# Moving four kinds of transfer from SyncE's queue to GpSimd's in an eight-core adaLN layer (chunked attention and a gated feed-forward)

## The chip, the cores and the metric

The kernel runs on the 8 cores of one Trainium2 chip. Each core works on its own half of one batch element, and no core talks to another. The metric is the device time in microseconds (us) of the slowest core.

## The reference

One layer on x of shape (4, 4096, 1024), float32. It has two halves, each with a layer norm that is scaled and shifted by rows made from a small conditioning vector c:

```python
mod = (silu(c) @ wmod).reshape(4, 6, 1, -1)
sa, ca, ga, sb, cb, gb = ...            # ga, gb kept at least 0.25 from zero
h = layernorm(x) * (1 + ca) + sa
x = x + ga * attn(h)
h = layernorm(x) * (1 + cb) + sb
x = x + gb * ffn(h)
```

The attention has 8 heads of width 128. Queries come in chunks of 12 and see 24 keys (their own 12 and the 12 before). To each logit a relative-position term is added:

```python
matrix_ac = einsum('bnchd,bnkhd->bhnck', q_blocked, k_ctx)
matrix_bd = einsum('bnchd,phd->bhncp', q_blocked, rel_k)   # p: 25 positions
matrix_bd = _rel_shift(matrix_bd)                          # row c moves right by c
attn = softmax(tanh((matrix_ac + matrix_bd) / 50) * 50)
```

The feed-forward mixes each token with the one before it, then computes sigmoid(xr Wr) * (relu(xk Wk)^2 Wv).

## The kernel before, in words

A core has 20 groups of 108 tokens, in 5 blocks of 4 groups. The program is written out, with no loop on the chip: a small class `Sched` collects one list for each of five instruction queues (`tensor`, `vector`, `scalar`, `syncq`, `gpsq`). Each queue runs its list strictly in order, and an entry first waits for the semaphores it depends on. `syncq` is SyncE (SP in the profile), `gpsq` is GpSimd (POOL). Every transfer goes through the helper `dma` (L192), which is therefore the line of all of them; they are told apart by their tiles.

**Start.** DVE sets all buffers to zero (until 42 us). SP copies the zeroed tile `tanhd` (109 rows of 1216 float32) over the scratch tensor `mir` in device memory (L232). POOL then issues `posr`, the eight pieces of `wq`, and, through two slots `mstage`, the 96 pieces of `wmod` from which TensorE makes the modulation rows (L283). Further weights follow between them; they are converted to bf16 on their way. SP loads `wpost` and `wv2` through one slot, for DVE to scale. At the end POOL loads `wrel` through `vtm` in 16 pieces of 128 rows.

**A block.** For 4 groups: SP loads x, layer norm, transposes; then q and k for the whole block. After that, group by group:

1. v (L648), the logits against the keys and against the 25 positions (L672, L677); DVE copies them out as `dense` (L685) and `bde` (109 rows, 8 heads, 25 numbers; L689).
2. The relative shift by way of device memory. `evA` (L699) writes `bde` into `mir` with a row step of 1217 instead of 1216 numbers, so each row lands one place further right: 109 x 8 runs of 100 bytes. `evB` (L703) writes a second diagonal for 108 rows, 108 x 8 runs of 44 bytes. When both have landed, `ev_mirl` (L706) reads the whole of `mir` back into `tanhd`: 109 rows of 4864 bytes.
3. DVE adds `tanhd` to `dense` (L709); tanh, mask, exp, normalisation, transposes (L739), attention times v (L754), the output projection `wpost` (L775).
4. The residual: `ev_xc` (L785) loads the group's x again into `xc` (a third x tile, named xt in the profile). It stands behind `ev_mirl` in its queue. DVE adds it to the projection (L788, L790).
5. Layer norm, transposes, the token mixing, Wr (L847), Wk (L883), Wv (L912), and the sum `x3t` (L929), which SP stores (from the second group on).

Nothing of the next group is issued ahead of step 2 of this one, except that v and the logits of a group follow the Wv product of the one before directly.

Of the kernel before, what the change touches and what calls it, by code (L numbers as in the profile page):

```python
# [15 lines left out]
H = 8  # L16
P = 25
NT, NR, NK = 108, 109, 120
# [54 lines left out]
def build_program():  # L73
    nc = bass.Bass("TRN2", target_bir_lowering=False)

    x_in = nc.dram_tensor("x_in", [T, HID], F32, kind="ExternalInput").ap()
# [13 lines left out]
    mir = nc.dram_tensor("mir", [NR, H * WID], F32, kind="Internal").ap()  # L90
# [11 lines left out]
    xc = xt[2]  # L102
# [16 lines left out]
    tanhd = e(nc.sbuf_tensor("tanhd", [NR, H * WID], F32))  # L119
    bde = e(nc.sbuf_tensor("bde", [NR, H * P], F32))  # L120
# [61 lines left out]
    def vop(fn, deps=()):  # L182
        return sch.op("vector", fn, deps)
# [7 lines left out]
    def dma(queue, out_ap, in_ap, deps=(), sem=None):  # L191
        return sch.op(queue, lambda g: g.dma_start(out=out_ap, in_=in_ap),  # L192
                      deps, sem=sem, inc=16)
# [3 lines left out]
    for dst, src in ((smask, mask_in), (skvm, kvm_in), (sident, id_in),  # L197
# [4 lines left out]
    ev_const = vop(lambda v: (  # L202
        v.memset(epsc[:], 1e-5), v.memset(onec[:], 1.0),
        v.memset(onerow[:], 1.0), v.memset(onesrowf[:], 1.0),
        v.memset(h1fm[:], 0.0), v.memset(qfm[:], 0.0), v.memset(kfm[:], 0.0),
        v.memset(h2fm[0][:], 0.0), v.memset(h2fm[1][:], 0.0),
        v.memset(dense[:], 0.0), v.memset(tanhd[:], 0.0),
        v.memset(probsn[:], 0.0), v.memset(avsb[:], 0.0),
        v.memset(kact[:], 0.0), v.memset(xkfm[:], 0.0),
        v.memset(vtm[:], 0.0), v.memset(rtm[:], 0.0),  # L210
# [18 lines left out]
                   sem="sld")  # L229
    for _i in range(8):  # L230
        ps_busy[_i] = ev_const
    ev_mirz = dma("syncq", mir, tanhd[:], deps=[ev_const], sem="sshear")  # L232

    ev_posr = dma("gpsq", posr[:, 0:8 * P], posr_in, deps=[ev_const], sem="sw_posr")
    ev_wld = {}
# [9 lines left out]
    def mk_cfm(t):  # L245
        for j in range(8):
# [6 lines left out]
                 deps=[ev_cfm_mm])  # L253
# [19 lines left out]
    for slot_i in range(6):  # L273
        ccA, ccB = MOD_ORDER[2 * slot_i], MOD_ORDER[2 * slot_i + 1]
        ev_pair = {}
        for k, cc in enumerate((ccA, ccB)):
            evm_last = None
            for ct in range(8):
# [3 lines left out]
                          deps=[slot_consumer[sl]], sem=f"smod{sl}")  # L282
# [3 lines left out]
                    deps=[evl, ev_cfm] + ([ps_busy[7]] if ct == 0 else []))  # L286
# [4 lines left out]
                deps=[evm_last, ev_modfree])  # L291
# [3 lines left out]
        if name == "sa":  # L295
            evm = top(colize_from(modrow), deps=[ev_ready, ps_busy[7], ev_const])
            ev_safm = vop(lambda v: v.tensor_copy(out=safm[:], in_=PM[0:128, 136:144]),
                          deps=[evm])
# [3 lines left out]
        elif name == "ca":  # L302
# [4 lines left out]
                          deps=[evm])  # L307
# [3 lines left out]
        elif name == "cb":  # L311
# [4 lines left out]
                          deps=[evm])  # L316
# [11 lines left out]
        else:  # L328
# [6 lines left out]
                       deps=[ev_a])  # L335
# [6 lines left out]
                       deps=[ev_m, ev_s])  # L342
            dst = gabc if name == "ga" else gbbc
            for half in range(2):
# [3 lines left out]
                    deps=[ev_g, ps_busy[7]])  # L348
                ev_gab[(name, half)] = vop(lambda v, d=dst, hf=half: v.tensor_copy(
                    out=d[:, 512 * hf:512 * hf + 512], in_=PM[0:128, 0:512]),  # L350
                    deps=[evbm])
# [16 lines left out]
    for i, (w, gnm) in enumerate((("wpost", "ga"), ("wv2", "gb"))):  # L368
        bc = gabc if gnm == "ga" else gbbc
        for ct in range(8):  # L370
# [3 lines left out]
                                  deps=[stg_consumed[slot]], sem="sstg0")  # L374
# [3 lines left out]
                deps=[ev_stg[(w, ct)], ev_gab[(gnm, 0)], ev_gab[(gnm, 1)]])  # L378
# [7 lines left out]
                   deps=[ev_small])  # L386
# [4 lines left out]
                   deps=[ev_small])  # L391
# [9 lines left out]
                 deps=[ev_qs2, ev_const])  # L401
    ev_qs4 = vop(lambda v: v.tensor_scalar(out=tc2[:], in0=pdsc[:], scalar1=0.0,
                                           scalar2=None, op0=ALU.max),
                 deps=[ev_small, ev_qs3])
# [8 lines left out]
    for pas, heads in ((0, (0, 1, 2, 3, 4, 5)), (1, (6, 7))):  # L413
        for ct in range(8):
            evl = dma("gpsq", wrelb[:], w_in["wrel"][128 * ct:128 * ct + 128, :],
                      deps=[prev_cons], sem="sw_wrel")
# [8 lines left out]
            deps = [evl, ev_posr]  # L425
# [139 lines left out]
    ev_tanhd_free = ev_sbWk2fm  # L565
    ev_store_last = None

    for blk in range(NBLK):
        bb = blk * BT
        if blk > 0:  # L570
# [3 lines left out]
                deps=[ev_h1fm_users])  # L574
# [4 lines left out]
        for gi in range(GPB):  # L579
            g = blk * GPB + gi  # L580
            ev_xlg = dma("syncq", xt[gi % 2][0:NT, :], x_in[g * NT:(g + 1) * NT, :],
                         deps=[ev_xfree[gi % 2]], sem=f"sxl{gi % 2}")
            evln = ln(xt[gi % 2][0:NT, :], NT, xn, xn2, g,
                      deps=[ev_xlg, ev_small],
# [4 lines left out]
                         g1fm, deps=[evln, ev_halo, ev_g1fm, ev_h1fm_users])  # L589
# [4 lines left out]
        for ot in range(8):  # L594
            bank = ot % 2

            def mk_q(t, o=ot, b=bank):
# [7 lines left out]
            deps = [ev_Adone, ps_busy[bank], ev_saWqfm, ev_qk_users] + \  # L605
# [7 lines left out]
                deps=[evm, ev_qs])  # L613
            ps_busy[bank] = eve
        for ot in range(8):
# [13 lines left out]
            deps = [ps_busy[bank], ev_row["saWk"]] + \  # L629
# [10 lines left out]
        for gi in range(GPB):  # L640
            g = blk * GPB + gi
# [3 lines left out]
            def mk_v(t, gi=gi):  # L645
                for half in range(2):
# [14 lines left out]
            deps = [ps_busy[0], ps_busy[1], ev_qkdone, ev_row["saWv"],  # L661
                    ev_vtm_free] + [ev_wld[("wv", ct)] for ct in range(8)]
# [7 lines left out]
            def mk_sc(t, gi=gi):  # L670
                for h in range(H):
# [16 lines left out]
                deps=[ev_sc, ev_dense_free])  # L688
# [3 lines left out]
                                                  h=H)[:, :, NK:NK + P]),  # L692
                deps=[ev_sc, ev_bde_free])
            for b_ in (2, 3, 4, 5):
                ps_busy[b_] = ev_be
            mirf = mir.rearrange("r w -> (r w)")
            diagA = bass.AP(mirf.tensor, mirf.offset + 15,
                            [[H * WID + 1, NR], [WID, H], [1, P]])
            evA = dma("syncq", diagA, bde[:, :].rearrange("r (h p) -> r h p", h=H),  # L699
                      deps=[ev_be, ev_mir_read], sem="sshear")  # L700
            diagB = bass.AP(mirf.tensor, mirf.offset + (H * WID + 1) - 10 + 14,
                            [[H * WID + 1, NT], [WID, H], [1, P - 14]])
            evB = dma("syncq", diagB,  # L703
                      bde[0:NT, :].rearrange("r (h p) -> r h p", h=H)[:, :, 14:P],
                      deps=[ev_be, ev_mir_read], sem="sshear")
            ev_mirl = dma("syncq", tanhd[:], mir, deps=[evA, evB, ev_tanhd_free],  # L706
                          sem="smir")
            ev_bde_free = ev_mirl
            ev_add = vop(lambda v: v.tensor_tensor(out=dense[:], in0=dense[:],  # L709
# [1 line left out]
                         deps=[ev_mirl, ev_de])  # L711
# [3 lines left out]
                        deps=[ev_add])  # L715
# [3 lines left out]
                        deps=[ev_th, ev_small])  # L719

            def mk_exp(s_):
                for h in range(H):
# [6 lines left out]
            ev_tanhd_free = ev_ex  # L729
            ev_rc = vop(lambda v: v.reciprocal(out=rec[:], in_=den[:]),  # L730
                        deps=[ev_ex])
# [5 lines left out]
                deps=[ev_rc, ev_ex, ev_probsn_free])  # L737
# [5 lines left out]
                deps=[ev_nm, ps_busy[6]])  # L743
# [3 lines left out]
                                                   h=H)[:, :, 0:NR],  # L747
                in_=PT16[0:NK, :].rearrange("p (h w) -> p h w", h=H)[:, :, 0:NR]),
                deps=[ev_pt, ev_att_free])
            ps_busy[6] = ev_ae  # L750

            def mk_av(t):
                for h in range(H):
# [13 lines left out]
                                                   h=H)[:, :, 0:NT]),  # L767
                deps=[ev_avm, ev_av_free])
# [3 lines left out]
            def mk_po(t):  # L772
                for half in range(2):
                    for h in range(H):
# [7 lines left out]
            ev_pom = top(mk_po, deps=[ev_ave, ev_wpost_done, ps_busy[0],  # L782
                                      ps_busy[1]])
            ev_av_free = ev_pom
            ev_xc = dma("syncq", xc[0:NT, :], x_in[g * NT:(g + 1) * NT, :],  # L785
                        deps=[ev_xc_free], sem="sxc")
            ev_x2 = vop(lambda v: (
                v.tensor_tensor(out=x2t[0:NT, 0:512], in0=PS[0:NT, 0:512],  # L788
# [3 lines left out]
                deps=[ev_pom, ev_x2_free, ev_xc])  # L792
# [11 lines left out]
                deps=[ev_h2fm_free[par], ev_h2fm_written[1 - par]])  # L804
            evfm2 = to_fm(xn2, lambda ct, par=par: h2fm[par][:, 112 * ct + 1:
                                                             112 * ct + 1 + NT],
                          g2fm, deps=[evln2, ev_hl, ev_g2fm, ev_h2fm_free[par]])
# [9 lines left out]
                deps=[evfm2, ev_rtm_free])  # L817
# [5 lines left out]
                deps=[ev_mx1, ev_small, ev_av_free])  # L823
# [10 lines left out]
                deps=[ev_mx3])  # L834
# [9 lines left out]
            def mk_r(t, base=base):  # L844
                for half in range(2):
# [18 lines left out]
            deps = [ev_mix, ev_row["sbWr"], ev_row["corrR"], ps_busy[2],  # L864
                    ps_busy[3], ev_const] + [ev_wld[("wr", ct)] for ct in range(8)]
# [6 lines left out]
                deps=[ev_rm, ev_rtm_free])  # L872
# [5 lines left out]
            for ot in range(8):  # L878
                bank = ot % 2

                def mk_k2(t, o=ot, b=bank, base=base):
                    for ct in range(8):
# [11 lines left out]
                deps = [ev_mix, ev_sbWk2fm, ev_row["corrK2"], ev_rm,  # L894
                        ps_busy[bank]] + [ev_wld[("wk2", ct)] for ct in range(8)]
# [5 lines left out]
                    deps=[ev_k2m, ev_kact_free])  # L901
# [7 lines left out]
            def mk_wv(t):  # L909
# [18 lines left out]
                deps=[ev_wvm, ev_x3_free[g % 2], ev_sg])  # L928
            ev_x3 = vop(lambda v, x3b=x3b: v.tensor_tensor(  # L929
                out=x3b[0:NT, :], in0=x3b[0:NT, :], in1=x2t[0:NT, :], op=ALU.add),  # L930
                deps=[ev_x3m, ev_x2])
# [22 lines left out]
def _get_nc():  # L954
    global _NC_CACHE
    if _NC_CACHE is None:
        _NC_CACHE = build_program()
    return _NC_CACHE
# [67 lines left out]
```

How the kernel before makes its waits and increments, by code:

```python
            def body(eng):  # L46
                waited = {}
                for fn, deps, sem, inc in self.qs[queue]:
                    agg = {}
                    for (ds, dv, dq) in deps:
                        if dv > agg.get(ds, 0):
                            agg[ds] = dv
                    for ds, dv in agg.items():
                        if waited.get(ds, 0) < dv:
                            eng.wait_ge(sems[ds], dv)
                            waited[ds] = dv
                    inst = fn(eng)
                    inst.then_inc(sems[sem], inc)
                if queue == "syncq":
                    for (ds, dv, dq) in final_waits:
                        if waited.get(ds, 0) < dv:
                            eng.wait_ge(sems[ds], dv)
                            waited[ds] = dv
```

## Time and profile before

| | us |
|---|---|
| median of 2 runs | 2919.22 (2916.32 to 2922.11) |
| the profiled execution, its own time | 2943.85 |
| its span on the slowest core (core 4) | 2942.3 |
| spans of the eight cores | 2892.7 to 2942.3 |
| busy on core 4: TensorE matmuls / VectorE / ScalarE / GpSimd | 954.2 / 614.2 / 421.9 / 81.2 |

The span is one execution as the profiler saw it, from the first to the last instruction of a core. "Busy" counts instructions that compute, and for POOL the time in which it prepares transfers. "Landing" is the time from the issue of a transfer until its last byte is confirmed. PE is TensorE, PEld its weight load, DVE VectorE, ACT ScalarE. The granted clock is that of TensorE as a share of full speed: 1.00 is 2.4 GHz, 0.50 is 1.2 GHz. Per core, the page counts these transfers on SP: 20 + 20 of `mir<-bde`, 20 of `tanhd<-mir`, 40 loads of x, 19 stores, 16 weight pieces of 128 rows, one `mir<-tanhd` and 9 small ones; and on POOL 153, all with 128 rows.

### The profile page before, as it was taken

The page shows a single profiled execution, that of the slowest core. Times are in us where ns is not written, and L with a number is a line of the kernel's source. Part 1 is how long each engine was busy: PE and PEld are TensorE (multiplying, and loading weights), DVE is VectorE, ACT ScalarE, POOL GpSimd, SP SyncE. Part 2 cuts the span into 40 slices and gives each one's busy share as a digit, 9 for nine tenths or more (in the row PEclk, how much of TensorE's full clock was granted, in tenths as well). Part 3 has the DMA queues.
Part 4 walks back from the last instruction along what each step waited for, and adds up shares of the span by engine and source line. Part 5 has one row for each costly group of instructions (what it writes and reads, how often), then busy time and mean ns, then how long its engine had stood idle before and what let it go on. Part 6 is the DMA issues. An engine that isn't in the chain of part 4 may idle for free.

```text
span 2942.3 us, 15189 instructions; the slowest of 8 cores (2892.7 to 2942.3 us)
## 1 busy us (share of the span) xinstructions
PE 954.2 (32%) x4864; PEld 508.7 (17%) x4864; DVE 614.2 (21%) x1700; ACT 421.9 (14%) x997; POOL 81.2 (3%) x157
## 2 busy tenths in 40 slices
PE   0333105532341434223351342235413424243234
PEld 0000002211220212112220121122201212121122
DVE  4000112321122212212231122132211223122112
ACT  0000000020121201211211121120211212012012
POOL 0212200000000000000000000000000000000000
PEclk9999998755665676556575665567656656665565
DMA  2455740000000000000010000000000000000000
GB/s 50 60 70 79 136 108 13 9 13 15 18 10 15 30 15 8 14 21 17 5 31 15 21 7 14 21 31 10 6 21 20 8 14 31 15 9 13 21 19 9
DMA packets 69586, 76.74 MB, mean 26 GB/s; under 512 B 39232, under 2 KB 51520, under 8 KB 69508
## 3 DMA queue, kind: packets, MB, share of 16 engines
q0 software_dynamic: 22032, 27.32, 6.6%
q1 hardware_dynamic: 47476, 48.45, 5.9%
q8 instruction: 40, 0.66, 0.1%
q14 instruction: 38, 0.31, 0.0%
HBM read 91.63 MB, written 11.44 MB: 35 GB/s over the span
## 4 chain that ended last, share of the span: by engine, by line
DMA 36%; PE 29%; DVE 17%; ACT 10%; issue 6%; POOL 1%; DVEq 0%; SPq 0%; ACTq 0%; POOLq 0%
DMA tanhd<-mir 15%; DMA mir<-bde 11%; DMA mstage<-wmod 6%; PE PS L775 4%; PE PS L912 4%; PE PS L847 4%; PE PS L883 3%; PE PS L648 2%; PE PS L599 2%; PE PS L620 2%; ACT xn L524 2%; ACT xn L723 2%; DVE s L488 2%; DMA xt<-wpost 1%; PE PT L532 1%
## 5 line engine op out<-in xcount | busy, mean ns | idle before, releaser
L739 PE MATMUL PT<-sident,probsn 109*120 109x109 bf16 x160 | 20.4, 308 | 1019.4 <-DVE probsn L732 1019.4
L739 PEld LDWEIGHTS PT<-sident,probsn 109*120 109x120 bf16 x160 | 17.5, 215 | 1020.8 <-issue 1020.8
L709 DVE TENSOR_TENSOR dense<-dense,tanhd 109x1216 f32<-109x1216 f32 x20 | 28.5, 1425 | 784.1 <-DMA tanhd<-mir 784.1
L847 PE MATMUL PS<-sb_wr,kact 128*108 128x512 bf16 x320 | 110.3, 507 | 137.7 <-DVE xkfm L835 137.7
L532 PE MATMUL PT<-sident,xn 108*128 108x108 bf16 x320 | 35.1, 290 | 327.2 <-ACT xn L524 327.2
L713 ACT ACTIVATE tanhd<-dense 109x1216 f32<-109x1216 f32 x20 | 24.3, 1216 | 803.1 <-DVE dense L709 803.0
L883 PE MATMUL PS<-xkfm,sb_wk 128*128 128x108 bf16 x1280 | 120.8, 259 | 33.3 <-ACT mstage L898 27.8
L775 PE MATMUL PS<-sb_wpost,avsb 128*108 128x512 bf16 x320 | 117.0, 546 | 26.2 <-DVE avsb L764 26.2
L912 PE MATMUL PS<-sb_wv,kact 128*108 128x512 bf16 x320 | 112.7, 530 | 21.0 <-ACT kact L902 21.0
L283 PE MATMUL PM<-mstage,cfm 128*1 128x512 bf16 x96 | 55.7, 587 | 179.3 <-DMA mstage<-wmod 176.8
L924 DVE TENSOR_TENSOR x3t<-PS,rtm 108x512 f32<-108x512 f32 x20 | 13.8, 691 | 453.0 <-PE PS L912 453.0
L883 PEld LDWEIGHTS PS<-xkfm,sb_wk 128*128 128x128 bf16 x1280 | 90.2, 122 | 56.3 <-issue 47.2
L532 PEld LDWEIGHTS PT<-sident,xn 108*128 108x128 bf16 x320 | 27.0, 138 | 340.7 <-issue 340.7
L847 PEld LDWEIGHTS PS<-sb_wr,kact 128*108 128x108 bf16 x320 | 50.5, 170 | 188.0 <-issue 178.0
L648 PE MATMUL PS<-sb_wv,h1fm 128*120 128x512 bf16 x320 | 76.6, 382 | 4.5 <-DVE kfm L632 4.5
L599 PE MATMUL PS<-h1fm,sb_wq 128*128 128x433 bf16 x320 | 72.7, 398 | 9.0 <-DVE h1fm L537 9.0
L775 PEld LDWEIGHTS PS<-sb_wpost,avsb 128*108 128x108 bf16 x320 | 58.3, 189 | 80.3 <-issue 73.6
L912 PEld LDWEIGHTS PS<-sb_wv,kact 128*108 128x108 bf16 x320 | 56.4, 183 | 71.5 <-issue 62.9
L868 ACT ACT_TABLE_LOAD x20 | 25.7, 1283 | 297.6 <-PE PS L858 297.6
L620 PE MATMUL PS<-h1fm,sb_wk 128*128 128x444 bf16 x320 | 66.9, 352 | 0.0
L713 ACT ACT_TABLE_LOAD x5 | 6.4, 1283 | 405.6 <-DVE dense L709 405.6
L898 ACT ACTIVATE mstage<-PS,sbWk2fm 128x108 bf16<-128x108 f32 x160 | 56.3, 352 | 28.4 <-PE PS L889 23.6
(198 smaller groups left out, 1474.5 us busy)
## 6 DMA issues: line engine op xcount, KB each, us to landing
xt<-x_in SPq DMA_DIRECT2D x40, 432.0 KB
mstage<-wmod POOLq DMA_DIRECT2D x96, 128.0 KB, 3.0
tanhd<-mir SPq DMA_DIRECT2D x20, 517.8 KB
out<-x3t SPq DMA_DIRECT2D x19, 432.0 KB
xt<-wpost SPq DMA_DIRECT2D x8, 512.0 KB, 5.1
sb_wk<-wk POOLq DMA_DIRECT2D x16, 256.0 KB, 13.5
vtm<-wrel POOLq DMA_DIRECT2D x16, 256.0 KB, 4.0
xt<-wv SPq DMA_DIRECT2D x8, 512.0 KB, 3.6
```

What stands on the lines that cost most here:

```text
L488: ev1 = vop(lambda v: v.tensor_reduce(out=s1[0:n_rows, :], in_=x_ap, axis=AX.X, op=ALU.add), deps=list(deps) + [prev])
L524: ev6 = sop(lambda s_: s_.activation(out=xn_out[0:n_rows, :], in_=x_ap, func=AF.Identity, bias=negmrm[0:n_rows, 0:1], scale=rstdm[0:n_rows ...
L532: evt = top(lambda t: [nc.tensor.transpose(out=PT16[:, 112 * ct:112 * ct + NT], in_=xn_ap[0:NT, 128 * ct:128 * ct + 128], identity=sident[ ...
L599: mm = nc.tensor.matmul(out=PS[0:128, 512 * b:512 * b + 433], lhsT=wsb["wq"][:, 1024 * ct + 128 * o: 1024 * ct + 128 * o + 128], rhs=h1fm[ ...
L620: nc.tensor.matmul(out=PS[0:128, 512 * b:512 * b + 444], lhsT=wsb["wk"][:, 1024 * ct + 128 * o: 1024 * ct + 128 * o + 128], rhs=h1fm[:, HS ...
L648: nc.tensor.matmul(out=PS[0:NK, 512 * half:512 * half + 512], lhsT=h1fm[:, HS * ct + 4 + NT * gi: HS * ct + 4 + NT * gi + NK], rhs=wsb["wv ...
L723: ins = s_.activation(out=probs[0:NR, 120 * h:120 * h + 120], in_=tanhd[:].rearrange("r (h w) -> r h w", h=H)[:, h, 16:136], func=AF.Exp, ...
L775: mm = nc.tensor.matmul(out=PS[0:NT, 512 * half:512 * half + 512], lhsT=avsb[:, 112 * h:112 * h + NT], rhs=wsb["wpost"][:, 1024 * h + 512 ...
L847: nc.tensor.matmul(out=PS[0:NT, 1024 + 512 * half:1024 + 512 * half + 512], lhsT=xrfm[:, 112 * ct:112 * ct + NT], rhs=wsb["wr"][:, 1024 * ...
L883: nc.tensor.matmul(out=PS[0:128, 512 * b:512 * b + NT], lhsT=wsb["wk2"][:, 1024 * ct + 128 * o: 1024 * ct + 128 * o + 128], rhs=xkfm[:, 11 ...
L898: ev_rl = sop(lambda s_, o=ot, b=bank: s_.activation(out=krelu[:, 0:NT], in_=PS[0:128, 512 * b:512 * b + NT], func=AF.Relu, scale=1.0, bia ...
L912: mm = nc.tensor.matmul(out=PS[0:NT, 1024 + 512 * half:1024 + 512 * half + 512], lhsT=kact[:, 112 * ct:112 * ct + NT], rhs=wsb["wv2"][:, 1 ...
```

## The change

Four kinds of transfer go to POOL's queue instead of SP's: the zeroing of `mir`, both diagonal writes, the read-back, and the second load of x. Dependencies, semaphores, sizes and layouts stay.

```diff
-    ev_mirz = dma("syncq", mir, tanhd[:], deps=[ev_const], sem="sshear")
+    ev_mirz = dma("gpsq", mir, tanhd[:], deps=[ev_const], sem="sshear")
...
-            evA = dma("syncq", diagA, bde[:, :].rearrange("r (h p) -> r h p", h=H),
+            evA = dma("gpsq", diagA, bde[:, :].rearrange("r (h p) -> r h p", h=H),
                       deps=[ev_be, ev_mir_read], sem="sshear")
...
-            evB = dma("syncq", diagB,
+            evB = dma("gpsq", diagB,
                       bde[0:NT, :].rearrange("r (h p) -> r h p", h=H)[:, :, 14:P],
                       deps=[ev_be, ev_mir_read], sem="sshear")
-            ev_mirl = dma("syncq", tanhd[:], mir, deps=[evA, evB, ev_tanhd_free],
+            ev_mirl = dma("gpsq", tanhd[:], mir, deps=[evA, evB, ev_tanhd_free],
                           sem="smir")
...
-            ev_xc = dma("syncq", xc[0:NT, :], x_in[g * NT:(g + 1) * NT, :],
+            ev_xc = dma("gpsq", xc[0:NT, :], x_in[g * NT:(g + 1) * NT, :],
                         deps=[ev_xc_free], sem="sxc")
```

SP's queue before, from the load of x of the first block into its third group; `mir<-bde` with 109 rows is `evA`, with 108 rows `evB`, and the single `xt<-x_in` behind `tanhd<-mir` is the second load of x:

```order
L192 DMA xt<-x_in 108x1024 [waits sem_scalar] x2
L192 DMA mir<-bde 109x8x25 [waits sem_vector,sem_sshear]
L192 DMA mir<-bde 108x8x11
L192 DMA tanhd<-mir 109x1216 [waits sem_sshear]
L192 DMA xt<-x_in 108x1024
L192 DMA mir<-bde 109x8x25 [waits sem_vector]
L192 DMA mir<-bde 108x8x11
L192 DMA tanhd<-mir 109x1216 [waits sem_sshear,sem_scalar]
L192 DMA xt<-x_in 108x1024
L192 DMA out<-x3t 108x1024 [waits sem_vector]
```

The same stretch of SP's queue now:

```order
L192 DMA xt<-x_in 108x1024 [waits sem_scalar] x2
L192 DMA out<-x3t 108x1024 [waits sem_vector] x3
L192 DMA xt<-x_in 108x1024 [waits sem_scalar] x4
L192 DMA out<-x3t 108x1024 [waits sem_vector] x4
L192 DMA xt<-x_in 108x1024 [waits sem_scalar] x4
```

The stores and loads of x keep their order; the four transfers of each group are gone from between them.

POOL's queue now, its beginning; the first row is the zeroing of `mir`, and the rest of these rows stood there before:

```order
L192 DMA mir<-tanhd 109x1216 [waits sem_vector]
L192 DMA probsn<-posr 128x200
L192 DMA sb_wq<-wq 128x1024 x8
L192 DMA mstage<-wmod 128x512 x2
L192 DMA mstage<-wmod 128x512 [waits sem_tensor] x30
```

The zeroing now stands ahead of everything that POOL issues.

POOL's queue now, from its last weights into the second group:

```order
L192 DMA vtm<-wrel 128x1024 [waits sem_tensor] x15
L192 DMA mir<-bde 109x8x25 [waits sem_vector,sem_sshear]
L192 DMA mir<-bde 108x8x11
L192 DMA tanhd<-mir 109x1216 [waits sem_sshear]
L192 DMA xt<-x_in 108x1024
L192 DMA mir<-bde 109x8x25 [waits sem_vector]
L192 DMA mir<-bde 108x8x11
L192 DMA tanhd<-mir 109x1216 [waits sem_sshear,sem_scalar]
L192 DMA xt<-x_in 108x1024
```

Before, this queue ended with `vtm<-wrel`; now 80 transfers follow, four for each group, in the order that they had on SP. The lists of TensorE, VectorE and ScalarE are the same in both kernels.

## Rows read from the trace of the kernel before

**Rows 1.** The page's first line, and the chain that ended last by line.

```profile
span 2942.3 us, 15189 instructions; the slowest of 8 cores (2892.7 to 2942.3 us)
...
by line: DMA tanhd<-mir 15.5%; DMA mir<-bde 10.7%; DMA mstage<-wmod 6.0%; issue 5.6%; PE PS L775 4.0%; PE PS L912 3.8%; PE PS L847 3.7%; PE PS L883 2.9%; PE PS L648 2.5%; PE PS L599 2.5%; PE PS L620 2.2%; ACT xn L524 1.7%; ACT xn L723 1.6%;
```

**Rows 2.** Pieces of that chain: start us, us, what.

```profile
570.16 0.28 DVE bde L689
570.57 0.24 SPq L192
...
570.86 15.15 DMA mir<-bde
586.08 22.62 DMA tanhd<-mir
...
608.86 1.44 DVE dense L709
...
628.73 0.69 DVE x2t L788
...
1546.86 16.81 DMA mir<-bde
...
2361.30 23.98 DMA tanhd<-mir
```

**Rows 3.** Waits: engine, line, for what: total us, times, longest.

```profile
DVE dense L709 <- DMA tanhd<-mir: 784.1, 20, 40.6
```

**Rows 4.** SP's issues in the first group's shift: start us, us.

```profile
570.57 12.04 SPq L192 DMA_DIRECT2D mir<-bde  x2
586.08 0.23 SPq L192 DMA_DIRECT2D tanhd<-mir  x1
```

**Rows 5.** DMA queues (packets, MB, share of 16 engines) and issues.

```profile
q0 software_dynamic: 22032, 27.32, 6.6%
q1 hardware_dynamic: 47476, 48.45, 5.9%
...
tanhd<-mir SPq DMA_DIRECT2D x20, 517.8 KB
...
mir<-bde SPq DMA_DIRECT2D x20, 85.2 KB
mir<-bde SPq DMA_DIRECT2D x20, 37.1 KB
```

**Rows 6.** Stretches: busy time by engine, granted clock, DMA share, GB/s.

```profile
core 4: us, PE busy (x) PEld busy (x) DVE busy (x) ACT busy (x) POOL busy (x), PEclk, DMA share, GB/s
570.50:586.00 15.50, 0.00 (x0) 0.00 (x0) 0.00 (x0) 0.00 (x0) 0.00 (x0) 0.55 0.12 8
...
600.00:608.00 8.00, 0.00 (x0) 0.00 (x0) 0.00 (x0) 0.00 (x0) 0.00 (x0) 0.50 0.06 27
...
66.00:77.00 11.00, 0.00 (x0) 0.00 (x0) 0.00 (x0) 0.00 (x0) 0.00 (x0) 1.00 0.07 20
```

**Rows 7.** POOL's issues by shape: busy us, mean ns of one.

```profile
L192 POOL DMA_DIRECT2D mstage<-wmod x96 | 51.0, 534 | 205.5 <-PE PM L283 202.9 <-issue 2.0
```

**Rows 8.** The chain: landings of transfers that POOL issued, and one of SP.

```profile
48.24 30.86 DMA mstage<-wmod
...
80.36 2.82 DMA mstage<-wmod
...
97.15 2.91 DMA mstage<-wmod
...
146.81 13.36 DMA mstage<-wmod
...
417.81 3.67 DMA vtm<-wrel
...
983.36 6.12 DMA xt<-x_in
```

**Rows 9.** The stretch of the first group behind the shift; columns as in rows 6.

```profile
608.80:668.00 59.20, 29.22 (x157) 17.08 (x157) 16.84 (x54) 17.36 (x44) 0.00 (x0) 0.65 0.00 1
```

## The prediction

> **What bounds the kernel now.** I read the page's first line and the chain that ended last, first. Two transfers head it: the read-back of `mir` with 15.5% of the span and the diagonal writes with 10.7% [rows 1]. Of 2942.3 us that is 456.1 and 314.8 us, so 22.8 and 15.7 us in each of 20 groups, 38.5 together. The pieces in order of time show the pattern: DVE's copy `bde`, then 15.15 us of `mir<-bde`, 22.62 us of `tanhd<-mir`, then DVE's add; the longest of the 20 are 16.81 and 23.98 us [rows 2]. The waits say the same: DVE's L709 waits 784.1 us in 20 times for the read-back [rows 3]. In this stretch PE, DVE, ACT and POOL do nothing at all [rows 6], so whatever these transfers gain or lose goes to the end of the program, one to one.
>
> Why are they slow? While the rest of the read-back runs, the 16 DMA engines are busy 0.06 of their time, moving 27 GB/s; 1/16 is 0.0625 [rows 6]. So one engine of 16 carries it: 517.8 KB in 22.8 us is 23 GB/s. The packet count supports this. All 153 POOL transfers have 128 rows, and 153 x (128 + 16) is 22032, the count of the software queue exactly: one packet a row, and one completion packet for each of 16 engines. SP's count of 47476 comes out exactly when a transfer of 109 rows has one completion packet, one of 108 rows has 12 and one of 128 rows 16: 20 x 873 + 20 x 876 + 21 x 110 + 59 x 120 + 16 x 144 + 802 for the nine small ones. With 16 for each of the 43 transfers of 109 rows it would be 645 more [rows 5]. So 109, a prime, puts everything on one engine. The first diagonal write has 872 runs on it, and SP needs 12.04 us to issue the pair, because this one engine takes them no faster [rows 4]. The DMA share of 0.12 there fits one full engine and some short work of the others [rows 6].
>
> The Trainium skill ("DMA: Bandwidth & Descriptors", section "Why a DMA increments its semaphore by 16 and not by 1") states this rule: the number of engines is the largest divisor, up to 16, of the outer dimensions. By that, the trace agrees for 109 and 108 rows. The same section names an exception: the software path gives some direct copies 16 engines, with the rows divided and rounded up. No row here shows it, since every software transfer of this trace has 128 rows.
>
> **The change, part by part.**
>
> Which queue issues a transfer decides who writes its descriptors, and so, possibly, over how many engines its rows go. That is the question here; the bytes stay. I take as likeliest that POOL spreads 109 rows over 16 engines, 7 a piece.
>
> *Read-back.* 7 x 4864 bytes is 34 KB an engine. The nearest row is `vtm<-wrel`, also issued by POOL, with 8 x 4096 bytes read an engine: 3.67 us to landing [rows 8]. With POOL's issue of 0.53 us [rows 7] and a semaphore hop of 0.3 us that is 4.5 us. The bounds: below, 3.35 us, the smaller `wmod` pieces' landing of 2.82 us [rows 8] plus the issue; above, if spread, 6.12 us, the load of x [rows 8]; and 23.1 us if it stays on one engine (22.8 plus POOL's issue of 0.53 instead of 0.23 us [rows 4, 7]). Saved at 4.5: 18.3 us a group.
>
> *The diagonal writes.* No row shows POOL writing so many descriptors. It needs 0.534 us for 144 packets, 3.7 ns each [rows 7]. The first write has 872 runs and 16 completions, the second 864 and 16: 3.3 + 3.3 us. The landing after that: 2.9 us as the small transfers have [rows 8], and 0.9 us for the last 55 packets of one engine at 16 ns (15.15 us for the 946 packets that the one engine has now [rows 2]). With a hop of 0.3 us it is 10.7 us against 15.7, so 5.0 us a group. The bounds are far apart. Below, 4.0 us: two issues at 0.53 us and the landing of 2.9, if the count costs POOL nothing. Above: 0.53 us may be nine steps of 59 ns in which 16 descriptors are written at once, and if a layout of 109 rows and three dimensions needs a step for each descriptor, 1768 of them would take 104 us. I take 3.7 ns, the only measured rate on this queue.
>
> *Second load of x.* It moves behind the read-back on POOL as it stood on SP, lands beside idle engines, and is wanted by DVE's L788 only at 628.73 us, after the projection, 20 us behind the landing at 608.7 [rows 2]. Its cost is nothing while it lands within that time; 6.12 us for such a load [rows 8] leave ample cover. With the cover gone it would cost its landing, 4 to 6 us.
>
> *Waits and what is behind them.* POOL's waits for both diagonal writes hold up only the read-back and the load of x, which waited behind the same on SP. SP's stores and loads of x lose these waits but each still stands behind the store of the group before, so no load of x starts earlier. Nothing gained, nothing lost.
>
> *Zeroing of `mir`.* It is 109 rows too. In the start the first piece of `wmod` lands only 30.86 us after its issue, while the next such case, behind eight pieces of `wk`, takes 13.36 us [rows 8]. From 66 to 77 us the DMA share is 0.07 at 20 GB/s, one engine again [rows 6]: the zeroing and that engine's share of the weights. The chain goes through this wait. Spread, its 518 KB cost each engine about 1.5 us, and the landing falls to some 17 us; POOL's 0.53 us for issuing it ahead of all else is included. Saved: 13 us, once. The bounds are a loss of 1 us (one engine, plus the issue) and a gain of 17.
>
> *The clock.* Behind the shift, TensorE is busy 29.2 us at a mean granted clock of 0.65 [rows 9], having fallen from full speed to 0.55 and 0.50 in the idle stretch [rows 6]. A wait of 15 us would still let it fall, so I put in nothing. At 1.00 throughout the 29.2 us would be 19.0, so at most 10 us a group might be gained, and at 0.60 2.4 us be lost.
>
> **The sum.** 20 x (18.3 + 5.0) is 466, with the zeroing 479 us. Against the profiled execution's 2943.85 that gives 2465 us. The runs shown have their median 24.6 us lower, at 2919.2, and the forecast for such runs is 2440 us. Within 2% of 2919, or 58 us, counts as no change.
>
> **The rivals.**
>
> *A: only the read-back (and the zeroing) spreads, the diagonals don't gain or get dearer.* Three dimensions with runs of 100 and 44 bytes are another layout than rows of 4864 bytes, and 1768 descriptors are many. For it: SP's own issue took 12.04 us for the pair [rows 4]. Against it: POOL's rate of 3.7 ns [rows 7]. At 15.7 us as now, the saving is 20 x 18.3 + 13 = 379 us, giving 2540. At 11 ns a descriptor (19.4 us to write them, 23.5 in all) it is 2540 + 156 = 2696, and at 15 ns 2838.
>
> *B: the change does not do what it could: the same division by 109.* Then each transfer has one engine as before, only POOL's issue is 0.3 us longer, three times a group: 2919 + 18 + 1, or 2938 us. For it: SP's packet counts show such a division at work [rows 5]. Against it: the descriptors come from another generator, whose only sizes here are multiples of 16.
>
> The Trainium skill ("DMA: Bandwidth & Descriptors", "SWDGE vs HWDGE vs iDMA" and "Issuing engine by pattern") speaks against the change: plain loads and stores belong on SP, whose descriptors come from hardware; first byte after about 0.6 us, against 1 us from GpSimd. By its figures alone the estimate is 2 x 0.4 us more in a group, 16 us in all. No run here has shown the two side by side yet.
>
> *C: POOL becomes the bound, and it is slower than before.* The place is the writing of the 1768 descriptors while all else waits. Even with the read-back spread, the group loses once that takes longer than 15.7 + 18.3 - 4.1 = 29.9 us, or 17 ns a descriptor. At 25 ns it is 44.2 + 4.1 = 48.3 us against 15.7: 32.6 - 18.3 = 14.3 us a group more, 2919 + 286 - 13 = 3192 us. For it: up to 59 ns cannot be excluded from the rows; against it: the 3.7 ns that all 153 transfers keep.
>
> **Chances.** Forecast 0.52, A 0.28, B 0.10, C 0.10. Faster by over 2% therefore 0.80, within 2% 0.10, slower 0.10. The range goes from 2330 (diagonals near their lower bound, 134 us less than taken, or 5 us a group from the clock) up to 2860, which takes in A to 15 ns a descriptor and leaves out B and C. The forecast's own range is 2330 to 2520.
>
> **What would show it.** Right, if the profile after has `tanhd<-mir` at 4 to 6 us in the chain, a software queue with 20 x (109 + 16) packets for it, POOL rows for the diagonals of about 3.3 us each, and a first `wmod` landing below 20 us. The step on spreading is wrong if the stretch of the read-back keeps a DMA share near 0.06. The step on POOL's rate is wrong if its rows for `mir<-bde` are over 6 us each; beyond 15 us each, rival C holds. If the chain shows `xt<-x_in` before L788, the cover of the second load was misjudged. If the waits shrink as said and the time does not follow, the clock row behind the shift must tell why.

## The result, and the profile after

The changed kernel takes 2763.4 us (median of 11 runs, 2759.6 to 2768.1), the kernel before 2934.0 us in 10 runs (2914.7 to 2953.4) on the same chips. The ratio is 0.943, 95% interval 0.941 to 0.946: 5.7% faster. Forecast were 2440 us out of 2919, which is 16.4%. The direction came true, and the time lies in the range, but the size was off by a factor of three. The median of the ten runs before lies 15 us above that of the first two, so ratios are the safer measure in all that follows. Executions that take over 1.5% longer than the fastest of their kernel are left out of the ratios, which concerns only two of the four executions of the kernel with 112 rows on SP (2416 and 2417 us).

The page of the changed kernel: its first line, its queues, POOL's time for the diagonal writes, and DVE's wait for the read-back:

```profile
span 2761.2 us, 15201 instructions; the slowest of 8 cores (2732.3 to 2761.2 us)
...
q0 software_dynamic: 35600, 50.88, 17.1%
q1 hardware_dynamic: 7786, 25.96, 2.9%
...
L192 POOL DMA_DIRECT2D mir<-bde x40 | 136.8, 3424 | 1746.4 <-DVE bde L689 1625.2 <-issue 121.2
...
L709 DVE TENSOR_TENSOR dense<-dense,tanhd 109x1216 f32<-109x1216 f32 x20 | 28.5, 1425 | 609.6 <-DMA tanhd<-mir 609.6
```

Against [rows 5] the hardware queue has lost 39690 packets, exactly those of the four moved kinds (20 x 873 + 20 x 876 + 21 x 110 + 20 x 120), while the software queue has only 13568 more. Yet its packets took 17.1% of the 16 engines' time in place of 6.6% [rows 5]. Few packets and much time: the reason comes below.

The chain of the changed kernel, by line and then its pieces in the shift of the second group (start us, us, what):

```profile
by line: DMA mir<-bde 12.8%; issue 6.9%; DMA mstage<-wmod 6.2%; PE PS L775 4.4%; POOL mir L192 4.2%; PE PS L912 4.1%; PE PS L847 4.0%; DMA tanhd<-mir 3.7%; PE PS L883 3.0%; PE PS L648 2.6%; PE PS L599 2.6%; PE PS L620 2.3%; ACT xn L524 1.8%
...
655.36 0.28 DVE bde L689
655.69 0.82 issue
656.50 5.82 POOL mir L192
662.32 17.63 DMA mir<-bde
...
680.06 0.51 issue
680.57 5.21 DMA tanhd<-mir
...
685.94 1.44 DVE dense L709
```

Read against [rows 1, 2]: the read-back fell from 15.5% to 3.7% of the span, from 22.6 us to 5.2 us. The diagonal writes went the other way. They were 15.15 us in one piece, and are now 5.82 us in which POOL writes descriptors (the new entry "POOL mir") and 17.63 us of transfer. From the end of `bde` to the start of L709 it was 38.4 us before and is 30.3 us now. That is 8.1 us a group between these two groups, 162 us in all; over all 20 groups DVE's wait for the read-back fell from 784.1 us [rows 3] to 609.6, 8.7 us a group.

Three stretches of the first group's shift in the changed kernel; the columns are those of [rows 6]: busy time by engine, granted clock, DMA share, GB/s.

```profile
561.00:566.70 5.70, 0.00 (x0) 0.00 (x0) 0.00 (x0) 0.00 (x0) 5.70 (x2) 0.50 0.00 0
568.00:578.00 10.00, 0.00 (x0) 0.00 (x0) 0.00 (x0) 0.00 (x0) 0.00 (x0) 0.50 0.83 9
585.30:588.00 2.70, 0.00 (x0) 0.00 (x0) 0.00 (x0) 0.00 (x0) 1.15 (x2) 0.50 0.49 160
```

While POOL writes the first diagonal's descriptors no DMA engine does anything. Then the 16 engines are 0.83 busy, but move only 9 GB/s, about what one engine moved before at a share of 0.12. The third row holds the start of the read-back and of the load of x behind it: 160 GB/s, where the read-back had 27 [rows 6].

The packet counts explain the second row. They come out exactly if POOL gives all 16 engines the same number of descriptors, and fills up with descriptors of 4 bytes ("fillings" from here on) where an engine has no data. The first diagonal write is 872 runs of one engine in 22 packets of up to 41 runs, and 22 packets of filling on each of the 15 others: (22 + 1) x 16 = 368. The second has 72 runs on each of 12 engines, in 2 packets: 48. The plain copies have 7 rows on an engine: 128. So 153 x 144 + 21 x 128 + 20 x 128 + 20 x 368 + 20 x 48 = 35600, the page's count. The trace's records of single packets agree by size: 420 packets of 4100 bytes, which is 41 runs of 100 in each of 21 packets a group, and 6300 packets of 164 bytes, which is 41 x 4, in 21 packets a group on 15 engines.

The start: the first piece of `wmod` now lands after 16.78 us in place of 30.86 [rows 8].

```profile
44.14 4.16 POOL sb_wq L192 x8
48.30 16.78 DMA mstage<-wmod
```

### The profile page after: what moved, and what is told of

Read it like the earlier page. It is cut to its first block, busy times and chain, and to the rows that moved or that the text cites. A ratio compares the mean times of both kernels' runs of the same rounds, so it can differ in the third digit from the quotient of the medians.

```text
span 2761.2 us, 15201 instructions; the slowest of 8 cores (2732.3 to 2761.2 us)
## 1 busy us (share of the span) xinstructions
PE 952.1 (34%) x4864; PEld 508.0 (18%) x4864; DVE 614.7 (22%) x1700; ACT 421.6 (15%) x997; POOL 241.9 (9%) x238
## 3 DMA queue, kind: packets, MB, share of 16 engines
q0 software_dynamic: 35600, 50.88, 17.1%
## 4 chain that ended last, share of the span: by engine, by line
PE 31%; DMA 27%; DVE 19%; ACT 10%; issue 7%; POOL 5%; DVEq 1%; ACTq 0%; POOLq 0%; SPq 0%
DMA mir<-bde 13%; DMA mstage<-wmod 6%; PE PS L775 4%; POOL mir L192 4%; PE PS L912 4%; PE PS L847 4%; DMA tanhd<-mir 4%; PE PS L883 3%; PE PS L648 3%; PE PS L599 3%; PE PS L620 2%; ACT xn L524 2%; ACT xn L723 2%; DVE s L488 2%; DMA xt<-wpost 1%
## 5 line engine op out<-in xcount | busy, mean ns | idle before, releaser
L192 POOL DMA_DIRECT2D mir<-bde x40 | 136.8, 3424 | 1746.4 <-DVE bde L689 1625.2
L709 DVE TENSOR_TENSOR dense<-dense,tanhd 109x1216 f32<-109x1216 f32 x20 | 28.5, 1425 | 609.6 <-DMA tanhd<-mir 609.6
L924 DVE TENSOR_TENSOR x3t<-PS,rtm 108x512 f32<-108x512 f32 x20 | 13.8, 692 | 455.1 <-PE PS L912 455.1
L192 POOL DMA_DIRECT2D mstage<-wmod x96 | 51.0, 533 | 197.7 <-PE PM L283 193.6
```

## The experiments

Two theories stood against each other, with side branches. **D, division:** what a transfer costs is set by the engines that its rows can be divided over. A plain copy of 109 rows gets 16 engines on POOL and one on SP; the three-dimensional write of 109 rows gets one on either. On POOL, moreover (part **S**), the engines begin only when all descriptors of a transfer are written. **N, number:** a transfer costs by its number of runs, wherever they go. All ratios are to the kernel before on the same chip.

### Only the read-back on POOL

```diff
-            ev_mirl = dma("syncq", tanhd[:], mir, deps=[evA, evB, ev_tanhd_free],
+            ev_mirl = dma("gpsq", tanhd[:], mir, deps=[evA, evB, ev_tanhd_free],
```

> Only the read-back (ev_mirl) goes to POOL; the two diagonal writes, the zeroing and the second load of x stay on SP. Theory D (division of rows: a plain copy of 109 rows is spread over 16 engines by POOL and sits on one when SP issues it; the three-dimensional write of 109 rows sits on one engine on either queue): the read-back falls from 22.8 us to the 5.8 us of the changed kernel (issue and landing), the writes stay at 15.7 us, so 20 x 17.0 = 340 us less, ratio near 0.884, better than the whole change (0.943). Rival N (number of runs: what a transfer costs on POOL goes by how many runs it has, wherever they go): the same for this run, since the read-back has few runs. Rival O (the read-back got short because the writes ahead of it are POOL's too): it stays above 15 us here, ratio above 0.95.

Measured: 0.890 (0.887 to 0.893), 2619 us. Two pieces of its chain:

```profile
566.71 15.50 DMA mir<-bde
582.84 4.94 DMA tanhd<-mir
```

One line of the change, alone, gives twice what the whole gives. O falls: the read-back is short behind SP's writes too. Its software queue has 24592 packets, 2560 more than before, 128 for each read-back: 7 rows on each of 16 engines, three fillings, 16 completions.

### Only the first diagonal write on POOL

```diff
-            evA = dma("syncq", diagA, bde[:, :].rearrange("r (h p) -> r h p", h=H),
-                      deps=[ev_be, ev_mir_read], sem="sshear")
+            evA = dma("gpsq", diagA, bde[:, :].rearrange("r (h p) -> r h p", h=H),
+                      deps=[ev_be, ev_mir_read], sem="sshA")
```

> Only the first diagonal write (ev A, 109 x 8 runs) goes to POOL, with a semaphore of its own; everything else stays on SP. Theory D, with its second part S (on POOL the engines begin only when all descriptors of the transfer are written): the first write takes 5.8 us of POOL's time, then some 17.5 us on one engine, with the semaphore hops 24 us in place of 15.7, so 20 x 8.3 = 166 us more, ratio near 1.057. Rival N (1736 runs share the loss of the changed kernel by their number): this write has half of the runs, so half of the 8.7 us a group, 87 us more, ratio 1.03.

Measured: 1.055 (1.051 to 1.059), 3103 us. D's figure was 1.057. The chain, and then the DMA row (40 slices of 1 us), a queue and an issue from 560 to 600 us:

```profile
569.59 23.72 DMA mir<-bde
593.43 22.26 DMA tanhd<-mir
```

```profile
DMA  0000000410000000878878888875300000000000
...
q0 software_dynamic: 368, 0.14, 25.4%
...
mir<-bde POOLq DMA_DIRECT2D x1, 85.2 KB, 23.7
```

Here one transfer is alone on POOL: 368 packets, the number worked out above. The DMA row shows nothing from 569.6 to 576, while POOL writes (to 575.4) and just after, then about 0.8 of all engines busy for 12 us. The engine with the data is not done then. In the packet records it works off 13 packets of 41 runs in 12.2 us (576.2 to 588.4) while the fillings go through the others, and the last eight in 3.7 us (to 592.1); the landing is at 593.3. Moving the first write alone loses 156 us, most of the 174 that the changed kernel loses on both writes (20 x 8.7 us), so N, which gave it half, falls.

### The first diagonal write cut at row 96, all on POOL

```diff
-            evA = dma("gpsq", diagA, bde[:, :].rearrange("r (h p) -> r h p", h=H),
-                      deps=[ev_be, ev_mir_read], sem="sshear")
+            evA0 = dma("gpsq", diagA0, bde3[0:96],
+                       deps=[ev_be, ev_mir_read], sem="sshear")
+            evA = dma("gpsq", diagA1, bde3[96:NR],
+                      deps=[ev_be, ev_mir_read], sem="sshear")
```

> The changed kernel with the first diagonal write cut into rows 0 to 95 and rows 96 to 108; same runs, same bytes, one transfer more, all on POOL. Theory D: 96 rows go over 16 engines with 48 runs each, 13 rows over 13 with 8 each. POOL's time for the three writes is 0.8 + 0.5 + 1.0 us, one engine then has 48 + 8 + 72 runs, 2 to 3 us, and the landing; 6 to 7 us in place of 24.4, so 350 us less than the changed kernel, ratio to before near 0.82. Rival N: the same 1736 runs, so no gain, ratio 0.943 or a little more.

Measured: 0.823 (0.819 to 0.827), 2419 us. POOL's issues (start us, us) and the chain in the second group:

```profile
635.70 2.39 POOL L192 DMA_DIRECT2D mir<-bde  x3 [68.87 <-DVE bde L689]
644.18 0.59 POOL L192 DMA_DIRECT2D tanhd<-mir  x1 [6.09 <-DMA mir<-bde]
```

```profile
635.70 1.40 POOL mir L192 x2
637.10 6.47 DMA mir<-bde
...
644.18 4.82 DMA tanhd<-mir
```

The same runs and bytes, in one transfer more, land in 7.9 us in place of 23.5. POOL's time also fell, from 6.84 us for two writes (136.8 us in 20 groups) to 2.39 for three. This fits a POOL that writes one descriptor for each of 16 engines in a step: 9 steps take 0.53 us [rows 7], 873 take 5.82 us, hence 6.1 ns a step and 0.48 us beside; for the three writes here, with 49, 9 and 73 steps, that makes 2.24 us. It pays for the longest engine's share, and not for the number of runs.

### The same cut, all on SP

```diff
-            evA = dma("syncq", diagA, bde[:, :].rearrange("r (h p) -> r h p", h=H),
-                      deps=[ev_be, ev_mir_read], sem="sshear")
+            evA0 = dma("syncq", diagA0, bde3[0:96],
+                       deps=[ev_be, ev_mir_read], sem="sshear")
+            evA = dma("syncq", diagA1, bde3[96:NR],
+                      deps=[ev_be, ev_mir_read], sem="sshear")
```

> The kernel before with the same cut, all on SP. Theory D: engine 0 carries 48 + 8 + 72 runs in place of 944, about 2 us at 16 ns, and the landing: about 5 us in place of 15.7, so 210 us less, ratio near 0.93; the read-back stays at 22.8 us. Rival N, in its form for SP (the queue passes on so many runs per us, 1736 in 15 us, whatever engine they are for): no change, ratio 1.00.

Measured: 0.937 (0.933 to 0.941), 2760 us. SP's issues in the first group and the chain in the second:

```profile
568.85 1.30 SPq L192 DMA_DIRECT2D mir<-bde  x3
575.78 0.23 SPq L192 DMA_DIRECT2D tanhd<-mir  x1
```

```profile
664.21 6.25 DMA mir<-bde
670.58 22.24 DMA tanhd<-mir
```

SP now issues three writes in 1.30 us, where two took 12.04 [rows 4], and they land in 6.25 us. That 12 us was thus no cost of issuing, but the wait for one full engine. The estimate of 5 us was a little low; the read-back stays, as D says. This kernel, with no queue changed, is at least as fast as the changed one (0.943).

### Only the zeroing on POOL

```diff
-    ev_mirz = dma("syncq", mir, tanhd[:], deps=[ev_const], sem="sshear")
+    ev_mirz = dma("gpsq", mir, tanhd[:], deps=[ev_const], sem="smirz")
```

> Only the zeroing of mir goes to POOL, with a semaphore of its own. Theory D with the prologue's chain: it is spread, the first wmod piece lands about 17 us after its issue in place of 30.9, and the program is 14 us shorter, ratio 0.995. Rival: another wait takes its place (the weights behind it), ratio 1.000 and a later wait in the start that is longer by as much.

Measured: 0.9953 (0.9927 to 0.9979), 13.8 us of 2944.8, with 6 and 22 us as the ends of the interval. Its chain has the first `wmod` piece with the time of the whole change:

```profile
48.28 16.79 DMA mstage<-wmod
```

### The first diagonal write on POOL in two halves by heads

```diff
-            evA = dma("gpsq", diagA, bde[:, :].rearrange("r (h p) -> r h p", h=H),
-                      deps=[ev_be, ev_mir_read], sem="sshear")
+            evA0 = dma("gpsq", diagA0, bde3[:, 0:H // 2, :],
+                       deps=[ev_be, ev_mir_read], sem="sshear")
+            evA = dma("gpsq", diagA1, bde3[:, H // 2:H, :],
+                      deps=[ev_be, ev_mir_read], sem="sshear")
```

> The changed kernel with the first diagonal write cut by heads: two writes of 109 rows with 4 heads each, 436 runs a piece, both on POOL. Theory D says both stay on one engine; its part S (engines begin only once all descriptors of a transfer are written) says that the first half begins after 3.1 us in place of 5.8, so some 2.7 us a group or 54 us less than the changed kernel if the two share an engine, ratio near 0.925; if the second half goes to another engine, up to 8 us a group less, ratio 0.885. Rival to S (the engines work while descriptors are still being written, and 17.5 us is just what remains): no gain, ratio 0.943. Rival N: no gain either.

Measured: 0.915 (0.913 to 0.918), 2695 us, 4.1 us a group less than the changed kernel (0.943 - 0.915 of 2934, by 20). POOL's issues in the second group:

```profile
661.10 9.02 POOL L192 DMA_DIRECT2D mir<-bde  x3 [69.86 <-DVE bde L689]
681.24 0.60 POOL L192 DMA_DIRECT2D tanhd<-mir  x1 [11.12 <-DMA mir<-bde]
```

Two stretches of the first group's shift, with the columns of [rows 6]:

```profile
569.96:573.90 3.94, 0.00 (x0) 0.00 (x0) 0.00 (x0) 0.00 (x0) 3.94 (x1) 0.50 0.00 0
573.90:578.00 4.10, 0.00 (x0) 0.00 (x0) 0.00 (x0) 0.00 (x0) 4.10 (x3) 0.50 0.64 9
```

The DMA engines stand still while POOL writes the first half, and are 0.64 busy while it writes the rest. From the start of the writes to the read-back it is 20.1 us, in the changed kernel 24.1 (656.50 to 680.57). The rival to S gave no gain and falls; writing and moving overlap once there are two transfers. The size lies between the two that were given, 2.7 and 8 us.

The packet records show where it comes from, and what ends the stage. Counted from the first packet with data, in the mean of 20 groups, the changed kernel's first write has its last data packet after 15.5 us, the last filling comes after 13.1, and the second write's last packet after 13.9. In the kernel with halves these are 11.5, 13.1 and 14.0 us. So the data went through faster here, at some 5.3 us for a half, and what came last were the packets of the second write, right behind the fillings. The fillings cost the engines 13 us in either kernel. POOL's time for the three writes is 9.0 us, where the steps alone give 0.48 + 437 x 0.0061 = 3.1 us for each half and 7.2 in all. Whether the halves share an engine, why a run takes less time in the halves, and why POOL is slower here, these runs leave open.

### The cut on SP, the rest on POOL

```diff
-            evA = dma("syncq", diagA, bde[:, :].rearrange("r (h p) -> r h p", h=H),
+            evA0 = dma("syncq", diagA0, bde3[0:96],
...
+            evA = dma("syncq", diagA1, bde3[96:NR],
...
-            ev_mirl = dma("syncq", tanhd[:], mir, deps=[evA, evB, ev_tanhd_free],
+            ev_mirl = dma("gpsq", tanhd[:], mir, deps=[evA, evB, ev_tanhd_free],
...
-            ev_xc = dma("syncq", xc[0:NT, :], x_in[g * NT:(g + 1) * NT, :],
+            ev_xc = dma("gpsq", xc[0:NT, :], x_in[g * NT:(g + 1) * NT, :],
```

(The zeroing goes to POOL as in the run above.)

> Diagonal writes on SP with the cut at row 96, the zeroing, the read-back and the second load of x on POOL. Theory D: writes 6.2 us (as seen on SP with the cut), read-back 5.5 us, first wmod landing 17 us: 38.5 - 11.9 = 26.6 us a group and 14 once, 546 us less, ratio near 0.815. Rival N: 20 x 17 + 14 with the writes unchanged, ratio 0.88.

Measured: 0.819 (0.816 to 0.823), 2415 us. D's sum holds; N gave 0.88. Against the cut on POOL (0.823) the 0.4% lie within the intervals, and DVE waits as long for the read-back in both (277.4 and 277.5 us): with few steps for each engine POOL's way costs little.

### 112 rows, everything on SP

```diff
+NP = 112
-    mir = nc.dram_tensor("mir", [NR, H * WID], F32, kind="Internal").ap()
+    mir = nc.dram_tensor("mir", [NP, H * WID], F32, kind="Internal").ap()
-    tanhd = e(nc.sbuf_tensor("tanhd", [NR, H * WID], F32))
-    bde = e(nc.sbuf_tensor("bde", [NR, H * P], F32))
+    tanhd = e(nc.sbuf_tensor("tanhd", [NP, H * WID], F32))
+    bde = e(nc.sbuf_tensor("bde", [NP, H * P], F32))
...
-                            [[H * WID + 1, NR], [WID, H], [1, P]])
+                            [[H * WID + 1, NP], [WID, H], [1, P]])
```

(Compute instructions go on using rows 0 to 108.)

> Nothing goes to POOL. The scratch tensor, tanhd and bde get 112 rows in place of 109 (three spare rows, never used by the computation), so that the first diagonal write, the read-back and the zeroing have 112 rows, all on SP. Theory D in its barest form: 112 divides by 16, so each transfer has all 16 engines; writes about 6 us, read-back about 5 us, zeroing spread: ratio near 0.80, without any change of queue. Rival Q (it is the queue: what POOL issues is quick, what SP issues is not): ratio 1.00 or, with three more rows, slightly above.

Measured: 0.806 (0.801 to 0.810), 2371 us, from two executions (2359 and 2384). This is the fastest kernel of the study, faster than the kernel before and the changed one by far, with not one transfer on another queue. The chain in the second group, the wait of DVE's add, and SP's issues (all lines are one further down in this kernel, so L710 is DVE's add and L193 the helper):

```profile
644.73 4.48 DMA mir<-bde
649.34 4.83 DMA tanhd<-mir
```

```profile
L710 DVE TENSOR_TENSOR dense<-dense,tanhd 109x1216 f32<-109x1216 f32 x20 | 28.5, 1426 | 201.4 <-DMA tanhd<-mir 201.4
```

```profile
644.37 0.88 SPq L193 DMA_DIRECT2D mir<-bde  x2
649.34 0.32 SPq L193 DMA_DIRECT2D tanhd<-mir  x1
```

Three spare rows bring the writes from 15.2 to 4.5 us and the read-back from 22.6 to 4.8, though both now move more bytes. DVE's wait is 201.4 us in place of 784.1 [rows 3], and it is 277 us in the two kernels with the cut that come next. Q, the queue as the cause, falls.

### 112 rows, everything on POOL

```diff
+NP = 112
...
-                            [[H * WID + 1, NR], [WID, H], [1, P]])
+                            [[H * WID + 1, NP], [WID, H], [1, P]])
```

(The changed kernel with the edits of the run above.)

> The changed kernel (all four kinds of transfer on POOL) with 112 rows in the scratch tensor, tanhd and bde. Theory D: with 112 rows the first diagonal write is spread on POOL too, 56 runs an engine; POOL's time for the two writes 0.8 + 1.0 us, landing some 5 us, the read-back 5.7 us as in the changed kernel: 13.5 us in place of 38.5 and 14 once, ratio near 0.825, about 2% behind the same rows on SP (0.806), which is then the price of POOL's way of writing descriptors. Rival N (runs cost on POOL wherever they go): 0.943.

Measured: 0.825 (0.821 to 0.828), 2426 us. POOL's row for the two writes:

```profile
L193 POOL DMA_DIRECT2D mir<-bde x40 | 37.3, 936 | 1734.8 <-DVE bde L690 1522.9
```

936 ns on average in place of 3424. At equal division POOL is 2% behind SP (0.825 against 0.806), as expected: some 2.8 us a group. DVE's wait for the read-back agrees, with 262.6 us against 201.4, which is 3.1 us a group. How it divides among descriptor times, hops and landing was not measured.

### Only the second load of x on POOL

```diff
-            ev_xc = dma("syncq", xc[0:NT, :], x_in[g * NT:(g + 1) * NT, :],
+            ev_xc = dma("gpsq", xc[0:NT, :], x_in[g * NT:(g + 1) * NT, :],
```

> Only the second load of x (ev_xc) goes to POOL. It is wanted 20 us after the read-back, so by itself it costs nothing: ratio 1.000. One way to a small loss: on SP it stands behind the read-back in the ring of engine 0, on POOL it has a ring of its own there and takes turns with the read-back's 109 rows; 7 rows of 4 KB at 23 GB/s are 1.2 us, 24 us in all, ratio 1.008.

Measured: 0.9957 (0.9929 to 0.9985), 0.4% faster. The loss that I had thought possible is not there; DVE's wait for the read-back is 777.0 us against 784.1 [rows 3]. That accounts for 7 us of some 13. What the rest is stays open; it is no more than runs of the kernel before differ among themselves.

## Why the prediction was right and wrong

**What bounds the kernel: right.** Both transfers lay bare on the path, and each us taken from them came off the end: 20 x 8.1 + 14 is 176 us (189 with DVE's mean of 8.7), and the spans differ by 181. With the cut on POOL, DVE's wait fell by 507 us, with the zeroing 521, and the time by 521 (0.177 of 2947).

**The read-back: right in kind, 1.2 us short.** 5.7 us with its issue (0.51 + 5.21) against 4.5; 5 to 6 us was inside its bounds. The guess that POOL divides 109 rows over 16 engines came true for plain copies, as the packet counts show: 128 packets each. The Trainium skill ("DMA: Bandwidth & Descriptors", section "Why a DMA increments its semaphore by 16 and not by 1") has this as its exception for some direct copies; the trace agrees, with 7 rows an engine, for the read-back, the zeroing and the load of x. Which copies it means the section does not say; here the three-dimensional writes kept to the divisor.

**The diagonal writes: here the step failed.** "I take as likeliest that POOL spreads 109 rows over 16 engines, 7 a piece" was carried over from the plain copy to the three-dimensional one. That one stayed on one engine: 872 runs, 17.6 us from the last descriptor to the landing, in place of 2.9 us of landing and "0.9 us for the last 55 packets of one engine". POOL's writing, 5.8 + 1.0 us, met the forecast of 3.3 + 3.3 in sum by accident (and the page's mean of 3424 ns looks like the sign "about 3.3 us each", but is a mean of 5.8 and 1.0): it goes by steps of 16 descriptors at 6.1 ns, 873 for the first write and 73 for the second, and not by 3.7 ns a run. Also, the sum let the landing of the first write pass under the writing of the second one; in truth no engine starts before the first write's descriptors are complete, so the 5.8 us stand in front of the 17.6. The hop of 0.3 us, for which the prediction names no row, was 0.9 us from `bde` to POOL's start (655.64 to 656.50). Together, from `bde` to the read-back's issue, 24.4 us against 10.7 forecast: 13.7 x 20 = 274 us. With 25 us for the read-back it is 299; 2440 + 299 = 2739, and the rest to 2763 is mostly the 15 us by which later runs of the kernel before lie higher.

**The rivals.** What came is A: the read-back and the zeroing spread, the diagonals dearer. Its middle case, 23.5 us for the writes, gave 2696 us; measured were 24.4 us for them. Its reason was another, though: I had priced it by POOL's rate for a run, and the cause was the division, B's rule, in this one transfer. A named the layout as what might part the two kinds, but never priced what follows when the first write keeps to one engine, namely POOL's writing and then all the runs one after another; B had the division, but for all transfers together. [Rows 5] had already shown the rule at work, and the change leaves the shape as it is; that should have weighed more against a full spread than 0.52 allowed. C did not come. The 16 us that the prediction set against POOL's queue as such were too few where the division is equal: with 112 rows POOL took 55 us more than SP (2426 against 2371).

**The zeroing: right.** 14.1 us (30.86 to 16.78) against 13, and 13.8 us when alone, with a wide interval (6 to 22).

**Second load of x, stores: right** that they cost nothing. **The clock: right** to put in nothing, and the granted clock over the whole span hardly moved: the eight cores had 0.682 to 0.694 before and 0.688 to 0.693 after. With the short shift of the cut on POOL, the cores' means are 0.720 to 0.729.

## What to carry to other kernels

Look at the row count of every transfer on the path, and at the DMA share beside its GB/s: a share near 1/16 at some 25 GB/s was one engine here, and the read-back of 109 rows was that, where 112 rows took a fifth of the time. Cure the shape before the queue; moving a transfer to POOL helped the plain copies of 109 rows here, but hurt the one with many short runs, for which POOL writes a step for each run of the fullest engine before anything moves. When a change bundles several transfers, price each by its own shape: here one line of five, alone, gained 11% and another, alone, cost 5.5%.

## What the runs showed of the hardware

- When POOL issues a transfer that has data for one engine, the other 15 work through as many fillings of 4 bytes. The DMA share of 0.83 at 9 GB/s is mostly these. They move nothing of use but take time: a packet of 41 takes an engine 0.47 us, and the second write's packets stand behind them.
- One engine took the 872 short runs of the first write in 12.7 us when SP issued them (14.6 ns each, packet records of the kernel before) and in 15.5 us when POOL did (18 ns). This is no fixed rate of POOL's: its runs went at 23 ns in the first 12 us and at 11 ns in the last 4 when the first write alone was POOL's, and in halves at 12 to 13 ns.
- POOL's time for a transfer was 0.48 us and 6.1 ns for each step of 16 descriptors, in transfers of 9 to 873 steps; with 437 steps and 4 heads it was more, and that is not explained.
- SP's issue of 12.04 us [rows 4] was a full engine that pushed back, and fell to 1.30 us for three writes once their runs were spread.
